# Four casts of a query/key split issued on ScalarE in place of VectorE, with the rest of the split regrouped

### Which function is being tuned?

```python
x = x + _L0_attn_ref(_layernorm(x), w_qkv, w_proj, q_norm_w, k_norm_w)
x = x + _L0_xattn_ref(_layernorm(x), ctx_1024, ctx_1024, mask, Wq, Wk, Wv, Wo, bo)   # 16 heads of 64
x = x + _L0_ffn_ref(_layernorm(x), ...)
# inside _L0_ffn_ref, the part that the change prepares:
#   q, k, v = split(layernorm(x) @ c_attn_w, 3);  16 heads of 8
#   att = softmax(causal(q @ k.T / sqrt(8)));  x = x + (att @ v) @ c_proj_w
x = x + _L1_attn_ref(_layernorm(x))
x = x + _L1_xattn_ref(_layernorm(x), ctx_1024, ctx_1024, ...)
x = x + _L1_ffn_ref(_layernorm(x), ...)
```

### Which lines change?

The four casts (two first parts, two second parts) leave VectorE's loop; ScalarE's functions `first_part` and `second_part`, which the first causal attention (s = 0) uses already, are called for s = 2 after the exponentials of items 9, 12, 15 and 18. On VectorE the subtraction for the second part moves from steps 8 and 11 to steps 11 and 14, the three repeats of the first part from steps 17, 18 and 19 all to step 16, and the third part with its repeat from steps 21 and 23 to steps 18 and 21.

```diff
--- before.py
+++ after.py
@@ -1158,6 +1158,10 @@
                         copy_zT(2, 0, z_bank[2, 0])
                     if b and i == 3:
                         copy_qkv(2, 0)
+                    if b and i in (9, 12):
+                        first_part(2, (i - 9) // 3)
+                    if b and i in (15, 18):
+                        second_part(2, (i - 15) // 3)
                     if i >= 4 and i % 2 == 0:
                         copy_pT((i - 4) // 2)
 
@@ -1578,17 +1582,6 @@
                 src = parts[:, :, part:part + HD].unsqueeze(2).to_broadcast([P, NT * H, times, HD])
                 return v.tensor_copy(dst, src)
 
-            def copy_first(i):
-
-                dve.wait_ge(sem("a2_qk_ready"), i + 1)
-                v.tensor_copy((qs_b[0], ks_b[0])[i][:, :, 0:HD], qk_b[:, 0, i]).then_inc(sem("a2_part1"), 1)
-
-            def copy_second(i):
-
-                dst, at = ((qs_b[0], 3 * HD), (ks_b[0], HD))[i]
-                dve.wait_ge(sem("a2_rest1"), i + 1)
-                v.tensor_copy(dst[:, :, at:at + HD], rest_b[:, 0, i]).then_inc(sem("a2_part2"), 1)
-
             def take_rest(s, i):
 
                 dve.wait_ge(sem(f"a{s}_part1"), i + 1)
@@ -1596,10 +1589,11 @@
                 v.tensor_tensor(rest_b[:, 0, i], qk_b[:, 0, i], first[:, :, 0:HD], ALU.subtract)\
                     .then_inc(sem(f"a{s}_rest1"), 1)
 
-            def repeat_first(i):
-
-                parts, at, times = ((qs_b[0], HD, 2), (ks_b[0], 3 * HD, 1), (ks_b[0], 5 * HD, 1))[i]
-                repeat_part(parts, at, 0, times)
+            def repeat_first():
+
+                repeat_part(qs_b[0], HD, 0, 2)
+                repeat_part(ks_b[0], 3 * HD, 0)
+                repeat_part(ks_b[0], 5 * HD, 0)
 
             def take_third(s, i):
 
@@ -1647,8 +1641,7 @@
                     dve.wait_ge(S("qk_ready"), 2)
                 for i in range(2):
                     take_rest(s, i)
-                for i in range(3):
-                    repeat_first(i)
+                repeat_first()
                 for i in range(2):
                     take_third(s, i)
 
@@ -1775,16 +1768,12 @@
                         invert(i - 1)
                     if b and i == 3:
                         take_heads(2)
-                    if b and i in (7, 10):
-                        copy_first((i - 7) // 3)
-                    if b and i in (8, 11):
-                        take_rest(2, (i - 8) // 3)
-                    if b and i in (13, 15):
-                        copy_second((i - 13) // 2)
-                    if b and i in (17, 18, 19):
-                        repeat_first(i - 17)
-                    if b and i in (21, 23):
-                        take_third(2, (i - 21) // 2)
+                    if b and i in (11, 14):
+                        take_rest(2, (i - 11) // 3)
+                    if b and i == 16:
+                        repeat_first()
+                    if b and i in (18, 21):
+                        take_third(2, (i - 18) // 3)
                     pair, r = divmod(i - 17, 8)
                     if r < 2 and 0 <= pair < XC // 2:
                         copy_oT(pair, r)
```

### What does the profiler show before the change?

The page is one execution under the profiler, slowest core; times in us unless marked ns, Lnnn a source line. Parts: engine busy times, 40 slices in busy tenths (PEclk is TensorE's granted clock), DMA queues, the critical chain, the costliest instruction groups (busy, mean ns, idle before and its releaser), DMA issues.

```text
span 602.4 us, 12048 instructions
## 1 busy us (share of the span) xinstructions
PE 546.2 (91%) x4211; PEld 331.9 (55%) x4211; DVE 343.3 (57%) x1570; ACT 365.4 (61%) x875; POOL 113.5 (19%) x208
## 2 busy tenths in 40 slices
PE   8898898989998879897989888999997999999998
PEld 4543444443544544463544544677764677667776
DVE  6867777836673568628687675766356251414112
ACT  3867877846982388715788785456635666445341
POOL 3179000002761157601700000000010000000000
PEclk9998999999999999998999999999999999999999
DMA  7700000000000000008000000000000000000000
GB/s 213 239 2 2 1 3 1 2 1 2 2 1 1 1 1 2 2 5 275 1 2 3 2 2 2 1 1 2 1 1 1 1 0 1 2 0 18 1 0 19
DMA packets 9595, 12.26 MB, mean 20 GB/s; under 512 B 2360, under 2 KB 7104, under 8 KB 9280
## 3 DMA queue, kind: packets, MB, share of 16 engines
q1 hardware_dynamic: 9536, 11.50, 6.2%
HBM read 10.97 MB, written 0.52 MB: 19 GB/s over the span
## 4 chain that ended last, share of the span: by engine, by line
PE 62%; ACT 13%; issue 12%; DVE 11%; POOL 1%; POOLq 0%; DVEq 0%; ACTq 0%
PE bank L704 11%; PE bank L721 11%; PE bank L464 5%; ACT pT L1139 3%; PE bank L401 3%; PE bank L426 3%; PE bank L629 3%; PE bank L668 2%; ACT pT L1069 2%; PE bank L591 2%; PE bank L437 2%; PE bank L607 2%; PE bank L293 2%; PE bank L345 1%; DVE ln_stats L1477 1%
## 5 line engine op out<-in xcount | busy, mean ns | idle before, releaser
L1671 DVE CUSTOM_DVE_ANT_0 rest<-bank,con 128x128 bf16<-128x128 f32 (+3 forms) x256 | 112.8, 487 | 43.0 <-PE bank L426 42.2
L1069 ACT ACTIVATE pT<-bank 128x512 f32<-128x512 f32 (+1 forms) x192 | 91.6, 535 | 18.2 <-PE bank L444 18.1
L1867 DVE SCALAR_TENSOR_TENSOR x<-bank,gate,x 128x128 f32<-128x128 f32 x128 | 36.2, 345 | 95.3 <-PE bank L721 94.8
L1187 ACT ACTIVATE wide<-bank,cols 128x512 f32<-128x512 f32 x64 | 42.8, 688 | 39.2 <-PE bank L704 39.2
L1139 ACT ACTIVATE pT<-pT,xneg 128x154 f32<-128x154 f32 x128 | 52.9, 415 | 16.8 <-DVE xneg L1744 14.4
L721 PEld LDWEIGHTS bank<-values_x,wide 128*128 128x128 f32 x512 | 59.4, 192 | 6.2 <-issue 6.2
L721 PE MATMUL bank<-values_x,wide 128*128 128x128 f32 x512 | 59.6, 275 | 0.0
L426 PE MATMUL bank<-qkT 64*128 64x128 bf16 (+3 forms) x256 | 54.2, 306 | 5.9 <-DVE top L1671 2.1
L1434 POOL TENSOR_TENSOR ln_r<-ln_var,ln_pow 128x4 f32<-128x4 f32 x12 | 12.2, 1014 | 248.1 <-DVE ln_var L1482 248.1
L704 PE MATMUL bank<-zT,early 128*128 128x512 f32 x128 | 57.8, 594 | 0.0
L1058 ACT COPY qkT<-bank 128x1024 bf16<-128x1024 bf16 x32 | 32.6, 1018 | 29.2 <-PE bank L401 28.0
(11 more groups left out here) (276 smaller groups left out, 926.3 us busy)
## 6 DMA issues: line engine op xcount, KB each, us to landing
early<-in_we SPq DMA_DIRECT2D x1, 2048.0 KB, 7.7
w_l<-in_w SPq DMA_DIRECT2D x1, 1024.0 KB, 7.0
x<-in_x SPq DMA_DIRECT2D x2, 256.0 KB, 3.6
early<-in_xWk SPq DMA_DIRECT2D x1, 512.0 KB, 6.1
early<-in_xWv SPq DMA_DIRECT2D x1, 512.0 KB, 7.1
early<-in_xWq SPq DMA_DIRECT2D x1, 512.0 KB, 8.1
early<-in_xWo SPq DMA_DIRECT2D x1, 512.0 KB, 7.6
con<-in_con SPq DMA_DIRECT2D x1, 384.0 KB, 3.6
```

The lines of the kernel that those rows point to most:

```text
L1069: af(pT[:, g % 3, hh, at:at + w], bank[4 + m % 3][:, 0:w], ACT.Exp)\
L1187: ins = af(hT[:, m % 8, :], bank[2 + m % 4][:], ACT.Silu, bias=be1[:, f:f + 1])
L1671: v.tensor_tensor_reduce(s_scr[:, i % 2, 0:w], bank[1 + n_item % 3][:, 0:w], causal[:, TOK - w:TOK], 1.0, LOWEST, ALU.add, ALU.max, top[:, ...
```

### How fast was the old version?

| what | value |
|---|---|
| time, median of 3 runs (lowest, highest) | 604.16 us (604.11, 608.87) |
| profiled execution: its own time | 604.16 us |
| profiled execution: span | 602.4 us |
| busy over the span: PE, DVE, ACT, POOL | 91%, 57%, 61%, 19% |
| chain of waits, whole span, by engine | PE 62%, ACT 13%, issue 12%, DVE 11% |
| 220 to 224 us: PE, DVE, ACT busy, of 4.00 us | 3.07, 3.38, 3.98 |
| 228 to 232 us: PE, DVE, ACT busy, of 4.00 us | 4.00, 2.51, 2.82 |
| 240 to 244 us: PE, DVE, ACT busy, of 4.00 us | 3.54, 2.64, 2.39 |

### What happened to the run time?

The edit cost 0.51% of the run time.

| | before | after |
|---|---|---|
| median of 20 runs (lowest, highest), us | 604.58 (602.16, 610.16) | 608.62 (605.79, 611.45) |
| profiled execution: its own time | 604.16 | 609.68 |
| profiled execution: span, granted clock | 602.4, 0.992 | 607.9, 0.98 |
| ratio after to before, 95% interval | | 1.0051 [1.0028, 1.0075] |

A forecast was written before the change was run, and what follows sets the result against it. No engine was taken to bound alone: ScalarE, then TensorE for stretches, with the chain passing through VectorE between. Terms of +0.4 and +0.7 less 0.3 and 0.6 gave +0.2 us, so 604.4 us, between 602.9 and 605.8.

The forecast's parts named there:

- ScalarE gets four casts, 616 ns each, and they mostly vanish in its idle gaps: Second cross-attention, ScalarE: four added casts, 2.5 us in all, against 7.0 us idle of 32, mostly waiting for VectorE's minima.
- The casts after items 9 and 12 vanish, and taking the subtraction from step 8 gains 0.3 us: Two ScalarE casts cost nothing, as TensorE is full there; VectorE's 0.67 us subtraction leaves the chain, some 0.3 us gained.
- The cast after item 15 costs 0.4 us, the third part at step 18 costs 0.7 us: ScalarE cast: perhaps 0.4 us lost; VectorE's third part and repeat, ahead of the copy of the values' result: some 0.7 us.
- Step 23 gains 0.4 to 0.9 us: VectorE's third part and its repeat leave step 23, where the repeat was on the chain: 0.4 to 0.9 us gained.
- The sum, +0.2 us: Whole change: +0.4 and +0.7 us lost, less 0.3 and 0.6 us gained, so the kernel 0.2 us slower.
- only the places that the work takes in the queues count: Second cross-attention: nothing waits for the parts themselves before the stage ends, so only their queue positions were priced.

### Why was the prediction wrong?

The main cause of the loss (604.58 us before, 608.62 us after, ratio 1.0051 [1.0028, 1.0075], some 3 us) is TensorE's clock. The change lets TensorE wait longer for VectorE in the second cross-attention, by 1.22 us within 7 us, and amid these waits, 1.5 us after the longest (1.62 us), the granted clock falls from 1.00 to 0.50 for some 7 us. In the trace that costs 2.53 us, the waits net 0.66 us, together 3.19 us. With ten matmuls whose result nobody reads put into the waits and all of the change kept, the clock stayed at 1.00 in that stretch, VectorE released TensorE no sooner, and the kernel took 605.60 us, 0.9973 [0.9944, 1.0003] of the kernel before. The executions agree: at a mean granted clock of 0.994 the kernel before took 602.05 to 602.42 us and the kernel after 602.93 us, but only 1 execution of 49 of the kernel after had a mean clock of 0.989 or more, for 37 of 64 of the kernel before. What of the 4.04 us between the medians goes beyond 3.19 us is not accounted for. The prediction had only waits in its sum; no term of it, and no rival, was the clock.

Point by point:

- **"ScalarE gets four casts, 616 ns each, and they mostly vanish in its idle gaps": right.** They took 604 ns each. The 7.0 us of idle time that the forecast started from stand in a row of its trace, the places of the gaps, behind items 9, 13 and 17, do not. With the casts moved and the rest of VectorE's order put back the kernel took 606.12 us, 0.9987 [0.9953, 1.0021] of before.
- **"The casts after items 9 and 12 vanish, and taking the subtraction from step 8 gains 0.3 us": right, taken together.** The part of the stage up to the last matmuls of the first group of values (from the first transpose of the items) went from 13.59 to 13.38 us, -0.21 us; the two were not measured apart.
- **"The cast after item 15 costs 0.4 us, the third part at step 18 costs 0.7 us": right in size.** The measured wait from one group of values to the next transpose was +1.22 us. The casts alone gave +0.44 us; putting back the third part alone took 0.88 us away. The block of three repeats at step 16, 1.29 us of VectorE in one piece, was left out of the sum. It made one wait of 1.62 us and shortened others, +0.48 us by itself, of which up to 0.2 us was TensorE already at half clock. The pieces do not add up: with casts and third parts moved but the repeats left in place it was +1.77 us.
- **"Step 23 gains 0.4 to 0.9 us": a little too much.** From the last matmuls of the second group of values to the transpose for the group behind it, 5.74 us became 5.39 us, -0.35 us.
- **The sum, +0.2 us: too low even without the clock, +0.66 us measured.** With the waits filled, where the clock played no part, the stretch from the first transpose of the items to the output projection took 45.75 us for 45.09 us.
- **The step that failed: "only the places that the work takes in the queues count".** The waits were priced at their own length, and a fall of TensorE's clock behind them was put at nothing without a reason. The loss was nearly five times the waits (3.19 us for a net 0.66 us), as the clock fell amid them. The trace of before had what was needed to ask: its clock fell elsewhere (0.91 as the mean of 40 to 60 us, 0.83 of 280 to 300 us), and at the place of the change TensorE already waited three times within 4 us (0.45, 0.64 and 0.33 us).
- **The range of the forecast, 602.9 to 605.8 us, is narrower than the spread of the kernel before,** whose 20 runs lie between 602.16 and 610.16 us. In a batch of 29 its runs with a mean granted clock of 0.994 took 602.1 to 602.4 us, those with 0.989 took 605.0 to 605.6 us, those with 0.980 took 609.1 to 610.2 us. A median of three runs, as the 604.16 us from which the sum started, is a draw from these levels.

My first theory after the result was wrong in part as well: it blamed the block of repeats for the wait. With only the repeats put back the kernel took 607.05 us, the time from one group of values to the next transpose was 7.56 us in place of 7.01 us, and the clock still fell. Yet the fall of the kernel after starts behind the wait that this block makes and ahead of the wait that the third part makes, so the block is not cleared of a part in the fall.

What stays open: what makes the clock fall, and which piece has to go for the loss to go. With the third parts put back the kernel took 605.91 us, 1.0008 [0.9972, 1.0045] of before, with no fall of the clock in that stretch of its trace; but in this stage TensorE had done the same up to the moment at which the clock of the kernel after falls, this interval meets that of the kernel after, and with the casts alone or the repeats grouped alone the clock did fall in the one execution traced, while their times, 0.9987 [0.9953, 1.0021] and 1.0000 [0.9963, 1.0037] of before, show no loss. It seems to be a matter of how often the fall comes, and single traces do not count that.

### What carries over to other kernels?

Where TensorE sits near its limit with short waits, price a reordering twice: once by the waits, and once by what happens if the granted clock halves behind them; here the second was four times the first. Look up the granted clock of the profile for every stretch, also of the kernel before, and list the executions by their mean granted clock before trusting a median. Work that "nobody waits for" should not stand ahead of the copy that releases TensorE's next transpose: one third part there made 0.88 us of wait. Ten matmuls in two waits went with a full clock here, and cost nothing in the trace (7.01 us with and without them), as the waits were there anyway.

### What did the runs show of the hardware?

- In both traces of the kernel after the clock fell at about 239.4 us, 1.5 and 0.8 us after a wait of 1.62 us had ended, with TensorE busy in between; the next waits, 0.96 and 0.53 us, came after the fall. With the repeats grouped alone a wait of 1.62 us had the fall behind it too, but with the third parts put back a wait of 1.61 us went by without one in the execution traced, and with the casts alone the clock fell behind waits of 0.44, 1.08 and 0.34 us. So the length of the longest wait does not tell.
- Once fallen, the clock of the kernel after stayed at 0.50 to 246 us although TensorE was busy without a gap from 240.6 us on. In the three traces with the longest falls there, the stretch from the transpose behind the waits to the end of the next group of values was 7.36, 7.69 and 7.88 us for 5.16 us, 2.2 to 2.7 us lost.
- Executions of one kernel on one chip fall into levels that go with the mean granted clock, with nothing else changed: in a batch of 29 of the kernel before, 602.1 to 602.4 us at 0.994, 603.8 to 603.9 us at 0.991, 605.0 to 605.6 us at 0.989, 606.9 to 609.0 us at 0.983 and 609.1 to 610.2 us at 0.980. The Trainium skill, "TensorE: Matmul & The Clock Gate", Part 1, says of the slow matmuls at the start of a kernel that their number varies from run to run; here a fall in mid-kernel varied too, as of two traces of the kernel before one had a half-clock stretch at 376 to 379 us and the other had not.
